# P transposed and V held in float32 in an attention and expert kernel, with one float32 product per head

### Which function is being tuned?

```python
x = x + attention(layernorm(x), ctx, ctx, mask, WQ, WK, WV, WO and their biases)
    # scores = q k^T / sqrt(64), masked; alpha = softmax(scores); z = alpha v; z WO^T + b
x = x + experts(layernorm(x), router_w, up_w, down_w)
    # softmax of the router's logits, best 4 of 8, weights renormalised
    # sum over the 4 of weight * (gelu(x up) down)
```

### What does the change do?

P transposed is kept as float32 in one buffer: VectorE copies it out of PSUM (`probs_out`), and ScalarE's copy is gone. V is kept as float32: ScalarE copies it out of PSUM (`values_out`), and VectorE's subtraction is gone. The product of P and V is one float32 matmul per head. The expert part uses the same memory through views of the new buffers, of the same sizes as before.

```diff
@@ -71 @@
-SPLIT_USES = ("z", "p0", "p1", "xn", "x2")
+SPLIT_USES = ("z", "xn", "x2")
...
 def t_use(i, group, kind):
-    return use_number(i, group, kind, SPLIT_USES + ("logits", "ranks"))
+    return use_number(i, group, kind, SPLIT_USES + ("p0", "p1", "logits", "ranks"))
...
-        v_hi = sb("v_hi", [P, 2, HD], F16)
-        v_lo = sb("v_lo", [P, 2, HD], F16)
+        v = sb("v", [P, 2, HD], F32)
...
-        pt = sb("pt", [P, 2, 2, GH, SEQ], F16)
-        pt_hi, pt_lo = pt[:, 0, :, :, :], pt[:, 1, :, :, :]
+        pt = sb("pt", [P, 2, GH, SEQ], F32)
...
@@ TensorE, pv @@
                     pe.wait_ge(t_lo_done, t_use(i, g, f"p{b}") + 1)
                     for j in range(GH):
                         h = GH * ((g - 1) % HG) + j
-                        v = slice(h * DK, (h + 1) * DK)
-                        last = three(z_bank[:, (GH * b + j) * DK:(GH * b + j + 1) * DK], pt_hi[:, b, j, :],
-                                     pt_lo[:, b, j, :], v_hi[:, b, v], v_lo[:, b, v], True, True)
+                        head = slice(h * DK, (h + 1) * DK)
+                        last = pe.matmul(z_bank[:, (GH * b + j) * DK:(GH * b + j + 1) * DK], pt[:, b, j, :],
+                                         v[:, b, head], start=True, stop=True)
                     last.then_inc(pv_done, 1)
...
@@ ScalarE @@
-            def probs_high(i, g, b):
-
-                if not isinstance(i, int) or HG * i + g - 1 >= 1:
-                    act.wait_ge(pv_done, 2 * (HG * i + g - 2) + b + 1)
-                act.wait_ge(t_full, t_use(i, g, f"p{b}") + 1)
-                act.activation(pt_hi[:, b, :, :].rearrange("p a b -> p (a b)"), trans_bank[t_bank(i, g, f"p{b}")][:, :],
-                               ACT.Copy).then_inc(t_hi_done, 1)
-
...
-            def values_high(n_step, gg):
+            def values_out(n_step, gg):
                 act.wait_ge(proj_full, 3 * n_step + 3)
-                act.activation(v_hi[:, :, gg * GH * DK:(gg + 1) * GH * DK],
+                act.activation(v[:, :, gg * GH * DK:(gg + 1) * GH * DK],
                                proj_bank[(3 * gg + 2) % 2][:, :].rearrange("p (a n) -> p a n", a=2),
-                               ACT.Copy, scale=1.0 / W_SCALE).then_inc(v_hi_done, 1)
+                               ACT.Copy, scale=1.0 / W_SCALE).then_inc(v_ready, 1)
...
-                if real(i, g - 1):
-                    probs_high(i, g, 0)
...
-                if real(i, g - 1) and late:
-                    probs_high(i, g, 1)
...
-                if real(i, g - 1) and not late:
-                    probs_high(i, g, 1)
...
@@ VectorE @@
-                if kind == 2:
-                    cols = slice(gg * GH * DK, (gg + 1) * GH * DK)
-                    dve.wait_ge(v_hi_done, n_step + 1)
-                    dve.scalar_tensor_tensor(out=v_lo[:, :, cols], in0=src, scalar=1.0 / W_SCALE, in1=v_hi[:, :, cols],
-                                             op0=ALU.mult, op1=ALU.subtract).then_inc(v_ready, 1)
-                    return
...
-                def probs_low(b):
-                    t_low(i, g, f"p{b}", pt_hi[:, b, :, :].rearrange("p a b -> p (a b)"),
-                          pt_lo[:, b, :, :].rearrange("p a b -> p (a b)"))
+                def probs_out(b):
+                    if not isinstance(i, int) or HG * i + g - 1 >= 1:
+                        dve.wait_ge(pv_done, 2 * (HG * i + g - 2) + b + 1)
+                    dve.wait_ge(t_full, t_use(i, g, f"p{b}") + 1)
+                    apart(dve)
+                    dve.tensor_copy(pt[:, b, :, :].rearrange("p a b -> p (a b)"),
+                                    trans_bank[t_bank(i, g, f"p{b}")][:, :]).then_inc(t_lo_done, 1)
...
-                if real(i, g + 3):
-                    proj_read_out(*ahead, 2)
```

More of the change, by code:

```diff
@@ L234, in xattn_ffn @@
         act_hi = probs_flat[:, 1024:2048].bitcast(F16).rearrange("p (q n t) -> p q n t", q=4, n=2)
-        act_lo = pt[:, :, :, :, :].rearrange("p a b h k -> p (a b h k)").rearrange("p (q n t) -> p q n t", q=4, n=2)
-        xt_hi = v_hi[:, :, :].rearrange("p a n -> p (a n)")[:, 0:2 * DC * TOK]
-        xt_lo = v_lo[:, :, :].rearrange("p a n -> p (a n)")[:, 0:2 * DC * TOK]
+        act_lo = pt[:, :, :, :].rearrange("p b h k -> p (b h k)").bitcast(F16).rearrange("p (q n t) -> p q n t", q=4, n=2)
+        xt_hi, xt_lo = (v[:, half_of, :].bitcast(F16)[:, 0:2 * DC * TOK] for half_of in range(2))
         y_out = y_rows[:, :].rearrange("p (b d) -> p b d", b=2)
@@ L273, in xattn_ffn @@
         q_read, k_read, v_ready = sem("q_read"), sem("k_read"), sem("v_ready")
-        v_hi_done = sem("v_hi_done")
         bv_hi_done, bv_ready, bias_full, bo_ready = (sem(n) for n in ("bv_hi_done", "bv_ready", "bias_full", "bo_ready"))
@@ L858, in slot @@
                 if real(i, g + 3):
-                    values_high(HG * i + g + 3, (g + 3) % HG)
+                    values_out(HG * i + g + 3, (g + 3) % HG)
                 if "xn" in bank_uses(i, g):
@@ L886, in _ @@
                 if use % 3 == 2:
-                    values_high(use // 3, use // 3)
+                    values_out(use // 3, use // 3)
             weight_high(12)
@@ L1110, in slot @@
                 if real(i, g - 1) and places:
-                    probs_low(0)
+                    probs_out(0)
                 if next_x:
@@ L1124, in slot @@
                 if real(i, g - 1) and places:
-                    probs_low(1)
+                    probs_out(1)
                 if real(i, g + 3):
@@ L1212, in _ @@
             for use in range(9):
-                if use % 3 != 1:
+                if use % 3 == 0:
                     proj_read_out(use // 3, use // 3, use % 3)
```

### What does the profiler show before the change?

The page is one execution under the profiler, slowest core; times in us unless marked ns, Lnnn a source line. Parts: engine busy times, 40 slices in busy tenths (PEclk is TensorE's granted clock), DMA queues, the critical chain, the costliest instruction groups (busy, mean ns, idle before and its releaser), DMA issues.

```text
span 904.6 us, 23908 instructions
## 1 busy us (share of the span) xinstructions
PE 752.8 (83%) x7329; PEld 648.7 (72%) x7330; DVE 468.0 (52%) x1308; ACT 473.9 (52%) x1183; POOL 426.3 (47%) x384
## 2 busy tenths in 40 slices
PE   5799997879797984305688888899999999999994
PEld 4588885768686874203567777778888888888883
DVE  4758785878686786341144543453333333333331
ACT  4677874768585775032354454544444444444441
POOL 2012254656464755744356555554444444444422
PEclk9999998999899998557799999999999999999998
DMA  8202030303031111300433233222333333333322
GB/s 300 79 8 95 19 106 8 105 6 105 9 102 52 35 51 34 71 0 13 135 89 64 54 92 93 37 39 47 47 47 47 49 49 47 47 49 50 47 30 24
DMA packets 58305, 53.85 MB, mean 60 GB/s; under 512 B 29664, under 2 KB 52832, under 8 KB 56096
## 3 DMA queue, kind: packets, MB, share of 16 engines
q0 software_dynamic: 19072, 20.60, 14.0%
q1 hardware_dynamic: 38480, 27.58, 11.1%
q10 hardware_dynamic: 720, 5.24, 1.7%
HBM read 38.85 MB, written 14.55 MB: 59 GB/s over the span
## 4 chain that ended last, share of the span: by engine, by line
PE 59%; DMA 10%; issue 8%; DVE 8%; POOL 7%; ACT 3%; another core or an unknown queue 1%; SPq 1%; DVEq 1%; POOLq 0%; ACTq 0%
PE bank L451 17%; PE bank L452 17%; PE bank L453 17%; POOL lists L1364 5%; DMA lists<-entry,slot_of 4%; DMA out<-y_rows,add_ids 4%; PE bank L497 3%; PE bank L467 2%; PE bank L491 2%; DVE rows L1008 1%; PE bank L483 1%; ACT pt L782 1%; DMA add_ids<-lists 1%; DVE y_rows L1305 1%
## 5 line engine op out<-in xcount | busy, mean ns | idle before, releaser
L1290 DVE TENSOR_TENSOR pt<-probs 128x512 f16<-128x512 f32 x156 | 131.9, 848 | 268.8 <-ACT probs L916 268.8
L1461 POOL DMA_INDIRECT out<-y_rows,add_ids x78 | 125.1, 1604 | 209.7 <-DVE y_rows L1305 195.4
L915 ACT ACTIVATE probs<-bank 128x512 f16<-128x512 f32 x156 | 93.2, 597 | 226.0 <-PE bank L453 219.1
L451 PE MATMUL bank<-e_w,probs 128*128 x624 | 171.0, 274 | 20.6 <-DVE y_rows L1305 20.6
L451 PE MATMUL bank<-v_hi,e_w 128*128 128x256 f16 x624 | 172.7, 277 | 8.2 <-issue 5.0
L452 PE MATMUL bank<-v_lo,e_w 128*128 128x256 f16 x624 | 172.6, 277 | 0.0
L453 PE MATMUL bank<-v_hi,e_w 128*128 128x256 f16 x624 | 172.5, 276 | 0.0
L452 PE MATMUL bank<-e_w,probs 128*128 x624 | 170.9, 274 | 0.0
L453 PE MATMUL bank<-e_w,pt 128*128 x624 | 170.6, 273 | 0.0
L1364 POOL DMA_INDIRECT lists<-entry,slot_of x128 | 130.0, 1016 | 46.5 <-issue 40.3
L773 ACT ACTIVATE probs<-probs,low 128x128 f32<-128x128 f32 x256 | 99.2, 392 | 10.8 <-DVE low L975 10.8
(11 more groups left out here) (163 smaller groups left out, 1648.2 us busy)
## 6 DMA issues: line engine op xcount, KB each, us to landing
stage<-in_expert_w SPq DMA_DIRECT2D x11, 1024.0 KB
stage<-in_expert_w ACTq DMA_DIRECT2D x5, 1024.0 KB
e_w<-in_attn_w SPq DMA_DIRECT2D x3, 768.0 KB, 8.3
x_in<-in_x SPq DMA_DIRECT2D x8, 256.0 KB, 4.5
ctxt<-in_ctx_t SPq DMA_DIRECT2D x8, 256.0 KB, 2.7
x_res<-in_x SPq DMA_DIRECT2D x8, 256.0 KB
out<-x SPq DMA_DIRECT2D x8, 256.0 KB
normed<-rows SPq DMA_DIRECT2D x8, 256.0 KB
```

Source lines behind the costliest of these rows:

```text
L451: pe.matmul(dst, left_hi, right_hi, start=first, stop=False, skip_group_check=check)
L915: act.activation(act_hi[:, q, :, :], flat, ACT.Gelu_apprx_tanh, scale=1.0 / W_SCALE).then_inc(gelu_hi_done, 1)
L1290: dve.tensor_tensor(act_lo[:, q, :, :], act_f[:, q % 2, :, :], act_hi[:, q, :, :], ALU.subtract).then_inc(act_ready, 1)
L1461: pool.indirect_dma_start(out=out_flat, out_offset=bass.IndirectOffsetOnAxis(ap=add_ids[:, sub, 0:1], axis=0), in_=y_out[:, sub, :], in_of ...
```

### How fast was the old version?

| | before |
|---|---|
| median of three runs | 914.92 us |
| the profiled execution | 906.35 us, span 904.6 us |
| granted TensorE clock, mean | 0.941 |
| TensorE matmul busy | 752.8 us, 83% |
| VectorE busy | 468.0 us, 52% |
| ScalarE busy | 473.9 us, 52% |
| GpSimd busy | 426.3 us, 47% |
| attention part: z made 32 times | from 46.2 to 365.5 us |
| 100 to 350 us, in stretches of 50 us | TensorE busy 84 to 90% of it, VectorE 69 to 81%, ScalarE 67 to 81% |

### What was expected?

No engine was taken as full in attention; handing on between engines cost time. TensorE loses 0.2 us a slot, wins back 0.28 plus about 0.2: net about 0.3 in 32 slots, some 10 us, giving 905 us (886 to 924).

### Faster or slower?

The edit hardly moved the run time (+0.5%).

After the change the kernel takes 916.27 us (912.7 to 921.36, median of 20 runs) against 911.13 us before (907.54 to 916.2, 20 runs in the same places): a ratio of 1.005, 95% interval 1.0029 to 1.007. It is slower by half a per cent, some 5 us. The profiled execution of after took 914.22 us, its span is 912.5 us, and the granted TensorE clock 0.936.

What follows compares the result with a forecast made beforehand.

Steps and rivals of the forecast that it cites:

- TensorE loses 0.2 us a slot: Attention part: float32 product of P and V, estimated at 0.6 to 1.2 us a slot against 0.70, costs TensorE 0.2 more.
- VectorE gets back 0.69 us of work and most of 0.76 us of waiting: Attention slot: VectorE drops V's low-half pass, 0.69 us, and most of its 0.76 us wait for ScalarE's copy of P.
- TensorE would win back 0.28 us of waits for P and 0.2 us of others in a slot: Attention slot: TensorE regains its 0.28 us weight-load wait for P's low half, plus about 0.2 us waiting on VectorE's results.
- the 15 us forecast: Attention part: TensorE's waits won back over all 32 slots, 15 us, set against the product's added cost.
- The way named to the other side: Attention part: float32 product costs 0.21 us a head, 32 us in all, against 15 us won back: near 931 us; slower 0.25.

### Why was the prediction wrong?

The forecast was 905 us, 10 us faster; measured was 5 us slower. It said where the change acts, what it removes and that the float32 product was the risk, and it failed by a size, and by counting waits as time to be won.

The main cause: the float32 product of P and V costs 0.216 us a head, 1.73 us a slot, where three f16 products cost 0.70, and the added 1.03 us in each of 32 slots fall on TensorE, the engine with the least room. With the same single copies, but three f16 products a head at the old price and z at its right size, the kernel took 0.988 of the time before (0.982 to 0.994), against 1.005 with the float32 product: 16 us of 911 (interval about 6 us either way). And the kernel before with its copies kept and its product made dearer by 1.14 us a slot took 1.028 (1.022 to 1.033). Both say the same from either side. Two kernels that ran on one chip, with single copies and one same move of a GpSimd instruction, took 917.6 us with the three f16 products and 930.0 us with the float32 product: 12 us by the medians, 16 by their ratios to the kernel before, for the product alone.

The four cases side by side, as ratios to the kernel before:

| | three f16 products, 0.70 us a slot | dear product, 1.73 to 1.84 us a slot |
|---|---|---|
| halves of P and V | 1 | 1.028 |
| single copies of P and V | 0.988 | 1.005 (the change) |

So the change is a gain of about 11 us by the single copies and a loss of about 16 us by the product, 5 us slower together.

Step by step:

- "TensorE loses 0.2 us a slot." This is the step that failed most: it measured 1.03 us. The estimate was taken from the float32 scores, 1.16 us for 16 records, read as 16 products. A slot has eight such products, and the profile writes two records for each. Read rightly, the row says 0.145 us a product with two sharing the array's rows, so by the same reasoning 0.145 to 0.29 us at full height, 1.2 to 2.3 us a slot; the measured 1.73 is its middle, 1.03 us above the old price and not 0.2. (The scores have 128 moving columns and this product 64, which the estimate left out.) The count was there to see: 16 records where the loops of the scores issue 2 x 2 x 2 products.
- "VectorE gets back 0.69 us of work and most of 0.76 us of waiting" a slot. The work it did get back, 0.6 us a slot, and the copy took 686 ns as forecast. The waiting moved: P's copy waited 5.6 us in place of 21.3, but VectorE then stood 19.1 us for the scores and 23.6 us for the product.
- That TensorE would win back 0.28 us of waits for P and 0.2 us of others in a slot, 15 us in 32 slots. This step failed too. With single f16 copies of P and V and three f16 products a head, TensorE's weight loads waited 7.7 us for P's copy, against 7.8 before, and the loop from the first to the last z took 318.6 us against 319.3. The wait of the weight loads did fall to 2.6 us after the change, but with eight f16 products a head and the old copies none is listed, so it went with the dearer product and not with the copies. VectorE's 33.5 us of waiting for ScalarE's copies of P and V had become 31.7 us of waiting for the scores and for ScalarE's copy of z. What the single copies won lies mostly ahead of the loop: z first appears at 40.1 us, not 46.2, and V's copy alone does that (40.0), since in the start of the kernel the two halves of V were made one after the other on the chain, about 5 us of it. So VectorE's waiting for P was not time that the loop got back, and that the single copies' 11 us come near the 15 us forecast is luck.
- The way named to the other side, 0.21 us a head and 1 us more a slot, to end near 931 us. Its price was right, and the loop grew by 17.3 us, which is what its 32 us less 15 come to; but the waits that it took off are not those that the copies removed, so the agreement is in good part luck. Its end was not right, as the start of the kernel won 5.6 us that it did not have. About half of the added TensorE time did not show in the loop; with all the old copies kept, about two thirds of 36 us showed in the time (25 us). The rest came out of time in which TensorE had stood idle, from 60 to 340 us: 1.16 us a slot before, 0.88 with the old copies and eight products a head, 0.65 after the change.
- Why the loop with single copies and the three f16 products stays at 10.3 us a slot is open. GpSimd's scatters, their landing and the mask penalty behind them stood on its chain with a fifth of it; with the penalty moved ahead of the landing the scatters and the landing are no longer among its larger shares (a tenth of it is waits without a named cause), and the time was 0.990 of before (0.982 to 0.998), no less than without the move (0.988).

One page of the Trainium skill bears on the price: "TensorE: Matmul & The Clock Gate", section "LDWEIGHTS (loading the stationary operand)", gives a weight load as its columns divided by 1.2 ns, and the section "Weight-path perf modes — Fast Weight Load (FWL) and DoubleRow" says that the faster weight load is not used for float32. An estimate from that page is 107 ns for 128 columns and, with the two records that the trace shows for each product, 213 ns for a head. The trace agrees: 1.73 us for 16 records is 108 ns a record, and about 29 ns for an f16 record of the same shape. No run here changed the weight load alone, so that it is the load and not the columns that sets the price is not shown.

### What carries over to other kernels?

Count products in the source and records in the profile before dividing a row's time: here a float32 product left two records, and the price came out at half. One float32 product in place of three f16 ones was no saving with a narrow moving side (64 columns): 0.216 us against 0.087 a head; wider ones were not measured. And work taken off two engines with room did not pay for work put on the fullest one: the time in which VectorE had waited in the middle of a slot went into other waits.

### What did the runs show of the hardware?

- A float32 product of 128 by 128 weights and 64 columns takes 0.216 us at the full clock (granted 1.00 from 257 to 262 us of after), in two records of 108 ns; f16 products of the same shape follow each other after about 29 ns (24 in 0.69 us, eight in 0.23 us).
- Float32 transposes of 128 by 128 leave one record each: from the first of four to the next instruction are 0.43 us (257.92 to 258.35 us in the timeline of after), 108 ns each, the same per record as the product.
- The kernel before took 906.4, 907.2 and 924.1 us (medians of 13 runs) on three chips; 2% between chips is more than anything that this change did, so only ratios to the kernel before on the same chip were compared.
